# Expert weights applied at the up projection, and a batch's expert outputs stored together

**Profiler page.** The page is one execution under the profiler, slowest core; times in us unless marked ns, Lnnn a source line. Parts: engine busy times, 40 slices in busy tenths (PEclk is TensorE's granted clock), DMA queues, the critical chain, the costliest instruction groups (busy, mean ns, idle before and its releaser), DMA issues. The chain is left out here.

```text
span 1351.4 us, 24670 instructions
## 1 busy us (share of the span) xinstructions
PE 1120.1 (83%) x7498; PEld 882.5 (65%) x7498; DVE 799.9 (59%) x2543; ACT 446.9 (33%) x1009; POOL 420.6 (31%) x530
## 2 busy tenths in 40 slices
PE   1789999999998449999973889888898429999990
PEld 1466676666666339999962666776667328999880
DVE  2645675675573346666646456666556446666665
ACT  0043433344333125555530221122212005555550
POOL 0032424434432223333331124332433222333330
PEclk9699999999998669999996999999989759999995
DMA  4233133123220011111113221322202011111116
GB/s 122 67 84 76 34 75 92 47 64 91 56 59 12 18 50 46 47 45 47 46 41 105 63 48 32 79 71 71 63 17 63 18 42 39 47 46 46 48 37 187
DMA packets 84667, 79.01 MB, mean 58 GB/s; under 512 B 17748, under 2 KB 62307, under 8 KB 84545
## 3 DMA queue, kind: packets, MB, share of 16 engines
q1 hardware_dynamic: 71680, 58.49, 17.9%
q0 software_dynamic: 8640, 16.87, 3.8%
q10 hardware_dynamic: 4224, 2.10, 0.5%
HBM read 28.57 MB, written 21.05 MB: 37 GB/s over the span
## 5 line engine op out<-in xcount | busy, mean ns | idle before, releaser
L1164 POOL DMA_INDIRECT by_token<-sb_y_out,sb_to_row x142 | 139.5, 982 | 300.4 <-DVE sb_y_out L1156 283.9
L480 PE MATMUL ps_yb<-sb_ident 128*128 128x128 f32 x896 | 121.6, 283 | 26.5 <-ACT sb_y_sum_b L651 21.8
L480 PEld LDWEIGHTS ps_yb<-sb_ident 128*128 128x128 f32 x896 | 107.9, 193 | 36.8 <-issue 21.5
L1141 DVE TENSOR_TENSOR sb_h_lo<-ps_eh,sb_h_hi 128x512 fp32r<-128x512 f32 x142 | 98.2, 692 | 52.1 <-ACT sb_h_hi L1124 52.1
L480 PE MATMUL ps_ya<-sb_ident 128*128 128x128 f32 x752 | 106.8, 288 | 9.4 <-DVE sb_q_lo_a L728 4.7
L1147 DVE SCALAR_TENSOR_TENSOR sb_h<-ps_eg,sb_up 128x512 f32<-128x512 f32 x142 | 98.2, 692 | 25.1 <-PE ps_eg L1103 7.2
L480 PEld LDWEIGHTS ps_ya<-sb_ident 128*128 128x128 f32 x752 | 95.5, 199 | 22.0 <-DVE sb_q_lo_a L728 10.9
L884 POOL DMA_INDIRECT gathered<-sb_rows_b,sb_at_row_b x64 | 62.5, 977 | 137.6 <-DVEq L825 120.5
L1110 PEld LDWEIGHTS ps_ey<-sb_w_down,sb_h_hi 128*128 128x128 f32 x568 | 87.7, 190 | 14.7 <-issue 3.3
L1091 PE MATMUL ps_eh<-sb_ident,sb_h 128*128 128x128 f32 x568 | 93.5, 288 | 2.9 <-DVE sb_h L1147 2.9
L1110 PE MATMUL ps_ey<-sb_w_down,sb_h_hi 128*128 x568 | 91.8, 284 | 2.7 <-DVE sb_y_out L1156 2.7
(11 more groups left out here) (316 smaller groups left out, 2576.9 us busy)
## 6 DMA issues: line engine op xcount, KB each, us to landing
sb_xg<-gathered SPq DMA_DIRECT2D x142, 64.5 KB, 1.8
sb_q_stack_a<-sb_q_hi_a SPq DMA_DIRECT2D x64, 128.0 KB, 2.4
sb_w_raw_a<-in_w_ffn SPq DMA_DIRECT2D x24, 256.0 KB, 2.8
sb_q_stack_a<-sb_q_lo_a SPq DMA_DIRECT2D x32, 128.0 KB, 2.4
sb_parts_b<-by_token SPq DMA_DIRECT2D x16, 256.0 KB, 3.5
sb_q_stack_b<-sb_q_hi_b SPq DMA_DIRECT2D x32, 128.0 KB, 2.3
sb_q_stack_b<-sb_q_lo_b SPq DMA_DIRECT2D x32, 128.0 KB, 2.4
sb_parts_out<-by_token SPq DMA_DIRECT2D x16, 256.0 KB, 4.8
```

What stands on the lines that cost most here:

```text
L480: pe.matmul(ps_y[:, 0:P], ident[:], ident[:], start=True, stop=True, skip_group_check=True)
L1141: dve.tensor_tensor(h_lo[:, k, :], ps_h[:], h_hi[:, k, :].bitcast(F32), ALU.subtract).then_inc(hl_done, 1)
L1164: pool.indirect_dma_start(by_token, bass.IndirectOffsetOnAxis(ap=to_row[:, k:k + 1], axis=0), y[:, k, :], None, bounds_check=2 * TOKENS - ...
```

**Old kernel.**

| what | value |
|---|---|
| median time | 1347.11 us |
| profiled execution: its own time, its span | 1353.16 us, 1351.4 us |
| busy: TensorE, VectorE, ScalarE, GpSimd | 1120.1, 799.9, 446.9, 420.6 us |
| mean granted TensorE clock | 0.917 |
| first expert stage and end of first attention, 380 to 690 us: TensorE busy | 267.37 of 310 us |
| second attention, 730 to 1030 us: TensorE, VectorE busy | 263.40, 175.53 of 300 us |
| last stage, 1325 to 1352 us: DMA moved | 6.30 MB, 12673 packets, mean 233 GB/s |
| the same, 1337 to 1340 us | 332 GB/s |
| loads of `by_token` parts, 256 KB each, issue to landing | 3.5 us (second attention), 4.8 us (last stage) |

**Task.**

```python
x = x + attn_a(layernorm(x))     # x: 8 batches x 512 tokens x 128, fp32
x = x + ffn(layernorm(x))
x = x + attn_b(layernorm(x))
x = x + ffn(layernorm(x))        # the same experts again

# ffn: 8 experts of width 512, each token goes to 2
scores = softmax(xt @ Wr.T)
k_scores, k_ids = top_k(scores, 2)
k_w = k_scores / (k_scores.sum(-1) + eps)
combine = sum(one_hot(k_ids, E) * k_w)
h = relu(xt @ Wg[e].T) * (xt @ Wu[e].T)
out = sum over e of combine[:, e] * (h @ Wd[e].T)
```

**Change tried.** The rows that are scattered to `gathered` get one more column, D + 1, with the token's weight for that choice. In the expert step ScalarE's copy of the up projection becomes an activation whose per-partition scale is that column, behind one more wait on the row load. The outputs then arrive already weighted, so the adds to `x` become plain adds of 512 elements in place of four multiply-adds of 128. `dest` places the 8 output rows of a partition and batch next to each other, and one DMA loads both choices of a batch, 4 KB a partition. In the last stage the loops of the three engines are unrolled in Python.

```diff
-XROW = D + 1
+XROW = D + 2
...
-    c["dest"] = (np.arange(2)[None, :, None] * TOKENS + t * P + p).astype(np.uint32).view(np.int32)
+    c["dest"] = ((t // TPB * P + p) * 2 * TPB + np.arange(2)[None, :, None] * TPB + t % TPB).astype(np.uint32).view(np.int32)
...
-        weight = sb("weight", [P, 2, NT])
...
                         if what == "add":
                             m, pm = (n, pn) if h == 0 else (n + 1, pb)
-                            dve.wait_ge(part_in[pm], 16 * (m - pm) + 32)
+                            dve.wait_ge(part_in[pm], 16 * (m // 2 + 1))
+                            tiles = flat(x[:, bass.ds(m * TPB, TPB), :])
                             for k in range(2):
                                 if k == 1:
                                     dve.wait_ge(part_step, 2 * m + 1)
-                                for t in range(TPB):
-                                    tile = bass.ds(m * TPB + t, 1)
-                                    ins = dve.scalar_tensor_tensor(
-                                        out=flat(x[:, tile, :]), in0=parts[:, pm, k, t, :], scalar=flat(weight[:, k:k + 1, tile]),
-                                        in1=flat(x[:, tile, :]), op0=ALU.mult, op1=ALU.add)
-                                ins.then_inc(part_step, 1)
+                                dve.tensor_tensor(tiles, tiles, flat(parts[:, pm, k, :, :]), ALU.add).then_inc(part_step, 1)
...
                                 for k in range(2):
-                                    ins = dve.tensor_tensor(weight[:, k, bass.ds(r * TPB, TPB)], top[k][:], r1[:], ALU.mult)
+                                    ins = dve.tensor_tensor(rows[:, k, :, D + 1], top[k][:], r1[:], ALU.mult)
...
                     def load_parts(m, p):
-                        src = by_token.rearrange("(k t p) d -> p k t d", k=2, p=P)
-                        for k in range(2):
-                            sp.dma_start(parts[:, p, k, :, :], src[:, k, bass.ds(m * TPB, TPB), :]).then_inc(part_in[p], 16)
+                        src = by_token.rearrange("(b p k t) d -> p b k t d", p=P, k=2, t=TPB)
+                        sp.dma_start(parts[:, p, :, :, :], src[:, m, :, :, :]).then_inc(part_in[p], 16)
...
                     if live(t, 0):
                         wait(act, u_full, t + 1)
-                        act.copy(up[:, u % 2, :], ps_u[u % 2][:]).then_inc(u_done, 1)
+                        wait(act, x_in[u], 16 * (t // RING + 1))
+                        act.activation(up[:, u % 2, :], ps_u[u % 2][:], ACT.Copy, scale=xg[:, u, D + 1:D + 2]).then_inc(u_done, 1)
...
-                src = by_token.rearrange("(k t p) d -> p k t d", k=2, p=P)
+                src = by_token.rearrange("(b p k t) d -> p b k t d", p=P, k=2, t=TPB)
                 with nc.Block(no_gpsimd_drain=True) as block:
                     @block.sync
                     def _(sp):
-                        def group(i, reused):
-                            for u in range(RING):
-                                b = i * RING + u
-                                if reused:
-                                    sp.wait_ge(added, b + 1 - RING)
-                                for k in range(2):
-                                    sp.dma_start(parts[:, u, k, :, :], src[:, k, bass.ds(b * TPB, TPB), :]).then_inc(part_in[u], 16)
-                        group(0, False)
-                        with sp.Fori(1, BATCH // RING) as i:
-                            group(i, True)
+                        for b in range(BATCH):
+                            wait(sp, added, b + 1 - RING)
+                            sp.dma_start(parts[:, b % RING, :, :, :], src[:, b, :, :, :]).then_inc(part_in[b % RING], 16)
...
+                        for b in range(BATCH):
+                            tiles = flat(x[:, bass.ds(b * TPB, TPB), :])
+                            dve.wait_ge(part_in[b % RING], 16 * (b // RING + 1))
+                            dve.tensor_tensor(tiles, tiles, flat(parts[:, b % RING, 0, :, :]), ALU.add).then_inc(first, 1)
+                            dve.wait_ge(first, b + 1)
+                            dve.tensor_tensor(tiles, tiles, flat(parts[:, b % RING, 1, :, :]), ALU.add).then_inc(added, 1)
```

More of the change, by code:

```diff
@@ L1243, in _ @@
                         out = io["out"].rearrange("b (t p) d -> p (b t) d", p=P)
-                        with act.Fori(0, BATCH) as b:
+                        for b in range(BATCH):
                             act.wait_ge(added, b + 1)
```

**Estimate beforehand.** The prediction took VectorE's chain to bound the last stage, DMA close behind, and TensorE to fill the expert steps. Terms of -5.5 - 2 - 2 + 4 = -5.5 us took 1347.1 to about 1341.5 us, range 1331 to 1353.

**Effect.** Faster: a run takes 0.55% less time than it did.

The changed kernel took 1347.4 us in the median of 22 runs (1338.91 to 1353.24), the kernel before 1355.18 us in 22 runs of the same occasions. The ratio is 0.9945, 95% interval 0.9924 to 0.9966: faster by 0.55%, about 7.5 us (4.6 to 10.3). The profiled execution took 1341.37 us, its span is 1339.6 us.

The account below looks back on a forecast made before the run.

Parts of the forecast that it names:

- Last stage: From its first load's issue to the end: 26.2 us falls to 20 to 21, 5.5 us saved, then limited by DMA.
- 4 KB packets: In the last stage's loads: expected to shorten them somewhat against 512-byte packets, with no separate size given.
- Head of the second attention: Where the first add waits for its load: one transfer and two adds should save about 2 us.
- Later batches of that attention: Second attention after its head: each batch frees VectorE for about 1 us; with TensorE 88% busy, 2 us saved in all.
- Expert steps: Up projection's copy with scale and one more wait: 0.03 us gets through in each of 142 steps, 4 us lost.
- The strongest way to the other side: Expert steps: copy's growth reaches the transposes, 0.12 us in 142 steps, 17 us against 9.5 saved; kernel about 1354.5 us.

**Why the prediction was right in size and off in its parts.**

The time fell by about 7.5 us (interval 4.6 to 10.3). The main cause is that the adds to `x` no longer multiply, since the expert outputs arrive weighted. In the last stage, which lost 5.4 us (26.2 to 20.8 us), the largest single step is the one from multiply-adds to plain adds of the same width, with the 4 KB loads and the unrolled loops in place: 24.3 to 21.1 us. VectorE's chain of adds fell there from 19.0 us to 13.4 us in all, and only with it shorter do the loads of 4 KB a partition count. A second part lies in the second attention, where the same plain adds save 1.0 us at the head and the stage as a whole was shorter in every profile.

The times of the whole kernels agree. With the 4 KB loads and the unrolled loops but the multiply-adds kept, the ratio to the kernel before was 0.9998 (0.9963 to 1.0034). With the plain adds but the old place of the rows it was 0.9948 (0.9920 to 0.9975), next to 0.9945 for the whole change.

- **Last stage, forecast 5.5 us, measured 5.4 us.** The forecast had VectorE as the limit before and the DMA engines after, and a stage of 20 to 21 us; it took 20.8 us, and the adds wait for the loads from the fifth batch on. It laid the gain on two wide adds in place of eight narrow ones, at 1.5 us a batch. The pace was 1.33 us while the data were there, but width was not the reason: with eight narrow plain adds a batch the stage took 21.1 us, within the scatter of the same stage (20.6 to 21.2 us in three profiles). Narrow plain adds go by at 1.75 us a batch, and from there on the loads set the pace for both. Four multiply-adds of 128 columns take 1.14 us, four plain adds 0.90 us; a batch of the former in unrolled loops takes 2.24 us.
- **What it needed both parts for.** With the new place of the output rows alone the stage took 25.9 us, with plain wide adds and unrolled loops on the old place, in two loads a batch, 23.7 us, with all of it 20.8 us. The forecast said of the 4 KB packets only that they shorten the loads somewhat. They are worth 0.3 us, no more than scatter, where VectorE sets the pace, and 2.9 us where it does not.
- **A part that was overlooked.** The loops of the stage were unrolled with the change, and the forecast had no term for it. With multiply-adds and the new place of the rows in both, unrolling alone took the stage from 25.9 to 24.3 us, of which 1.1 us lies in the adds.
- **Head of the second attention, forecast 2 us, measured 1.0 us.** The first adds fell from 2.31 to 1.42 us and the wait ahead of them by 0.1 us. The second batch's adds start after the copy of the first and are not on that path, and one transfer instead of two gave nothing: with the two loads put back the head stayed at 11.9 us.
- **Later batches of that attention, forecast 2 us, by this way none.** The forecast counted on VectorE being free 1 us sooner in each batch. VectorE is busy 0.9 us less a batch, and the batch takes 41.4 us in both kernels at full clock. VectorE was busy 27 of 41.4 us; its adds end no wait of TensorE there.
- **The clock in that attention, no term in the forecast.** The whole stage took 397.3 to 398.4 us in three profiled kernels with multiply-adds and 391.4 to 393.7 us in five with plain adds, 3.6 to 7.0 us less, while TensorE's granted clock was at 1.2 GHz for 77 to 83 us in place of 90 to 91 us. One more such stretch cost a batch 1.7 us (43.1 us at a mean clock of 0.96, 41.4 us at 1.00). The difference goes with the plain adds and the weights in the rows: it stays when the output rows are put back at their old place, and when the up projection is copied without its scale. What makes the clock differ is open.
- **Expert steps, forecast 4 us of loss, measured none at full clock.** This term was mis-sized. The copy grew by 0.10 us (587 to 690 ns), but the product waits for the last gate matmul too, and starts 0.75 us behind the copy's start with either copy. The copy ended 0.16 us ahead of the product; growth to 0.06 us ahead is hidden whole. The added wait moved nothing that shows in the step. The forecast let a part of a hidden growth through, where such a gap hides all or, past its end, nothing. Of the two expert stages as wholes less is known: 434.8 to 438.7 us together in four profiles without the scale, 438.0 to 441.8 us in three with it.
- **The sum.** A loss of 4 us that full-clock steps do not show, 3 us of gain that did not come by the ways forecast, and the gain at the lower clock level that was not forecast go against each other, so 5.5 us forecast lie in the interval of the 7.5 us measured. That closeness is in part luck. The time itself was forecast as 1341.5 us and came out as 1347.4 us: the forecast counted from 1347.1 us, the median of 3 runs, and in 22 runs the kernel before has a median of 1355.18 us.
- **The strongest way to the other side** was a copy whose growth reaches the transposes, 0.12 us in 142 steps. It did not happen, but it is real: with the scaled copy split in two halves, which end 0.15 us later, the step grew by 0.12 us and the kernel took 1363.13 us, 14 us more than the changed kernel by the ratios.

**What to carry to other kernels.**

Look in the stage itself for the engine that repeats without a wait, and for the one right behind it: a change to the second is worth nothing until the first has moved, so a layout and the arithmetic that it feeds are to be judged together. Work moved from a stage's limit to an engine that ends ahead of its reader is free up to the gap and costs in full past it; read the gap to the hundredth of a microsecond, since here 0.10 us fitted and 0.25 us did not. Before giving credit to fewer instructions, price the operation itself. And compare whole stages over several profiles, not only steps at full clock: here the second attention was shorter in every profile with plain adds, which its full-clock batches of 41.4 us do not show.

**What the runs showed of the hardware.**

**A multiply-add with a weight for each partition is slower back to back than a plain add.** On 128x128 tiles in SBUF four multiply-adds take 1.14 us and four plain adds 0.90 us; one of them shows 346 and 287 ns. Two plain adds of 128x512, 692 ns each, take 1.41 us in a row.

**A scale from SBUF costs ScalarE 0.10 us.** The same tile, 128x512 from PSUM, took 587 ns copied and 690 ns with the scale. The Trainium skill (page "ScalarE: Activation LUTs", section "What ACT_TABLE_LOAD costs") gives about 93 ns for each per-partition pointer operand. The trace agrees within 10 ns, with 103 ns.

**Packets of 4 KB move faster than those of 512 bytes from the same memory.** While only loads ran, at the same busy share of the DMA engines (1.00), the kernel before and then the one with the new place alone (stretch and length, busy engines, clock, DMA share, GB/s):

```profile
1327.00:1330.00 3.00, 0.00 (x0) 0.00 (x0) 0.62 (x3) 0.00 (x0) 0.00 (x0) 0.50 1.00 280
```

```profile
1328.50:1331.50 3.00, 0.00 (x0) 0.00 (x0) 1.07 (x4) 0.00 (x0) 0.00 (x0) 0.50 1.00 408
```

The Trainium skill (page "DMA: Bandwidth & Descriptors", section "Why small descriptors are slow (HBM only)") names a fixed overhead of about 3 cycles a packet, one cycle for 32 bytes. By its figures, as an estimate, that is 19 cycles for 16 at 512 bytes, 19% more, and 131 for 128 at 4 KB, 2% more. The direction agrees; the measured difference, 280 to 408 GB/s or 46%, is larger, and with loads and stores mixed 512-byte packets reached 332 GB/s.
